# Attention's accumulator banks: a ring of four for the maxima and of two for the scores, in place of two rings of three

## The chip, the cores and the metric

One NeuronCore of a Trainium2 chip runs the whole program in one launch. The time is device microseconds (us) from launch to end, taken as the median over runs of the same kernel. Five engines run side by side, each through its own list of instructions in order, and wait for each other through semaphores: PE multiplies matrices, ACT applies functions, DVE and POOL work on vectors, SP issues transfers. PE writes its products into eight accumulator banks (the tensor `ps`, banks 0 to 7), which ACT and DVE read.

## The reference, cut to what matters

Two transformer layers over x of 1 x 2048 x 256 with a context of 1 x 1601 x 192; 16 heads of 16 columns. Each layer is a cross attention and a small mixture of experts. The attention of either layer:

```python
q = (x_normed @ Wq + bq)                  # 2048 x 256, 16 heads
k, v = ctx @ Wk + bk, ctx @ Wv + bv       # 1601 x 256
attn = softmax(einsum('bhqd,bhkd->bhqk', q, k) * HEAD_DIM ** -0.5)
x = x + einsum('bhqk,bhkd->bhqd', attn, v) @ Wo + bo
```

Behind the first attention stand a gated layer of 8 experts with a capacity of 100 tokens, behind the second one with 8 experts that choose 512 tokens each. The softmax needs the maximum over all 1601 keys of each query and head.

## The kernel before, in words

**Blocks and units.** The 2048 queries are worked on in blocks of 512, four per layer, so 8 blocks `vb` over both layers. A block has four groups `g` of four heads. A unit `u` is one group of one block: 32 units. The 1601 keys are cut into 13 tiles `kt` of 128 (the last has 65). One pass of a unit over one tile is called a step here: 32 x 13 = 416 steps.

**What a step does.** Each score, 128 keys by 512 queries for one head, is a product on PE (`score`, L872: four matmuls in four column tiles, side by side) into a bank of `ps`. ACT turns it into probabilities (`probabilities`, L1206). When the four heads of a tile are done, `weigh` (L890) multiplies them by the values and adds up into bank 6 (`PVB`). The maximum is subtracted inside the product, through extra rows of the stacked queries; so it has to be known a unit ahead. For that PE multiplies queries by keys once more (`max_item`, L844: 128 queries by 401 keys, four matmuls side by side), 64 such items for each unit, and DVE reduces each to a column (`max_item` in the vector block, L1408). The items of unit `u + 1` (from tile 10 on, of `u + 2`) are spread over the steps of unit `u`: five in each step, four at tile 10 (`ITEMS`). When all 64 are in, DVE joins them (L1414), POOL splits the result in three parts (L619 to L623), PE turns them (`turn_max`, L856), ACT copies them and SP moves them into the query stack (`move_rows`, L427), where the first score of the next unit waits for them.

**The order on PE** is written out by hand in `unit` of the tensor block. With S0 to S3 for the scores of the four heads, M for one item of a maximum and W for `weigh` of the tile before, a step is

`S0 M S1 M W M S2 M S3 M`

and behind the last M stands, in 166 of the 416 steps, one piece of other work in bank 7 (`MISC`): transposes, projections, gates, key and value products of the second layer, or `turn_max`. In the last unit no maxima are left, and the order is `S0 S1 S2 W S3`. ACT runs a step's four exponentials in the order of the heads, with other copies between the second and the third; W waits for the fourth exponential of the tile before. DVE runs the reductions in the order of the items, with other vector work between them in some steps.

**Who waits for a bank.** Maxima have banks 0 to 2, scores banks 3 to 5 (`SCB = 3`). `bank_of(n)` gives the bank of the n-th item of a unit (64 maxima, 52 scores) and `ago`, how many items before its last user stands: 3 as a rule, but 2, 4, 2 and 4 for n = 3, 4, 5 and 6, as 64 and 52 both leave 1 when divided by 3 and the ring has to close at the unit's end. `max_item` on PE waits for the reduction `ago` items back (`s_mx`), `score` for the exponential `ago` scores back (`s_exp`).

**Around attention.** Ahead of unit 0, PE computes its 64 maxima and the first 14 of unit 1 alone, with the value products of layer 0 (L729) between the first of them. Behind the last unit follow the routing and the experts of the second layer, which the change doesn't touch.

Of the kernel before, what the change touches and what calls it, by code (L numbers as in the profile page):

```python
# [6 lines left out]
ACT = mybir.ActivationFunctionType  # L7
# [44 lines left out]
def build_two_layers(nc, x, ctx_768, L0_xattn_q_w, L0_xattn_q_b, L0_xattn_kv_w, L0_xattn_kv_b,  # L52
# [16 lines left out]
    MC = -(-M // 4)  # L69
    MSTART = [min(n * (MC - 1), M - MC) for n in range(4)]  # L70
    assert MSTART[3] + MC == M and all(b - a <= MC for a, b in zip(MSTART, MSTART[1:]))
    SCALE = HD ** -0.5
# [20 lines left out]
    assert sum(map(sum, ITEMS)) == 64  # L93
    AHEAD = sum(map(sum, ITEMS[TURN:]))

    def bank_of(n):


        return ((0, 1, 2, 1)[n] if n < 4 else (n - 4) % 3), {3: 2, 4: 4, 5: 2, 6: 4}.get(n, 3)


    VFIRST = 6
    SEED = 6.245059194660779e18
# [20 lines left out]
    def rows(kt):  # L124
        return P if kt < KT - 1 else LAST
# [7 lines left out]
    with ExitStack() as ctx:  # L133
        def sb(name, shape, dt=F32):
            return ctx.enter_context(nc.sbuf_tensor(name, shape, dt))

        def sem(name):
            return ctx.enter_context(nc.semaphore(name))

        ps = ctx.enter_context(nc.psum_tensor("ps", [P, 8, 512], F32))  # L140
        MISC = 7
        PVB = 6
        SCB = 3


        xs = sb("x_resident", [P, NT, C])
# [3 lines left out]
        probs = big[:, :].rearrange("p (s j q) -> p s j q", s=2, j=4)  # L150
# [26 lines left out]
        mpart = sb("max_of_chunks", [P, 2, 16, 4])  # L177
# [113 lines left out]
        s_mx = sem("max_reduced")  # L291
# [6 lines left out]
        s_exp = sem("probs_ready")  # L298
# [396 lines left out]
        def _(pe):  # L695
            pe.wait_ge(s_const, 1)
            pe.wait_ge(s_ctx, 32)
            for c, cw in ((0, P), (1, CK1)):
                for b, (k0, kn) in enumerate(KB):
                    for kt in range(4 * b, min(4 * b + 4, KT)):  # L700
                        r = rows(kt)
# [129 lines left out]
            mx_free = Count()  # L831

            def max_item(vb, g, n):

                j, t, chunk = n // 16, n // 4 % 4, n % 4
                h = 4 * g + j
                bank, ago = bank_of(n)
                mx_free.next()
                if mx_free.n > ago:
                    pe.wait_ge(s_mx, mx_free.now() - ago)  # L840
                q0 = (vb & 1) * (H * 512) + h * 512 + t * P
                m0 = MSTART[chunk]
                for c0 in range(0, P, COLS):
                    ins = pe.matmul(ps[c0:c0 + COLS, bank, 0:MC], Qs[0:MAXROW, q0 + c0:q0 + c0 + COLS],  # L844
                                    ks[0:MAXROW, h, m0:m0 + MC], start=True, stop=True, tile_position=(0, c0))
                ins.then_inc(s_mxmm, 1)
# [13 lines left out]
            sc_free = Count()  # L860

            def score(vb, g, kt, j):
                r = rows(kt)
                h = 4 * g + j
                bank, ago = bank_of(4 * kt + j)
                sc_free.next()
                if sc_free.n > ago:
                    pe.wait_ge(s_exp, sc_free.now() - ago)
                q0 = (vb & 1) * (H * 512) + h * 512
                for c0 in range(0, r, COLS):  # L870
                    c1 = min(c0 + COLS, r)
                    ins = pe.matmul(ps[c0:c1, SCB + bank, :], ks[0:ROWS, h, kt * P + c0:kt * P + c1],  # L872
                                    Qs[0:ROWS, q0:q0 + 512], start=True, stop=True, tile_position=(0, c0))
                ins.then_inc(s_sc, 1)
# [55 lines left out]
            def unit(u):  # L930
# [5 lines left out]
                def items(place):  # L936
                    nonlocal n
                    v = u + 1 if kt < TURN else u + 2
                    if v < NU:
                        for _ in range(ITEMS[kt][place]):  # L940
                            max_item(v // G, v % G, n)
                            n += 1

                for kt in range(KT):
# [4 lines left out]
                    if kt == 0:  # L949
                        pe.wait_ge(s_mrow, 48 * (u + 1))  # L950
                    score(vb, g, kt, 0)
                    items(0)
                    score(vb, g, kt, 1)
                    items(1)
                    if kt > 0:
                        if not more:
                            score(vb, g, kt, 2)
                        weigh(u, kt - 1)
                    else:
                        if u > 0:  # L960
                            weigh(u - 1, KT - 1)
# [57 lines left out]
            for n in range(64):  # L1019
                max_item(0, 0, n)  # L1020
                if n % 4 == 0 and n // 4 + VFIRST < KT:
                    value_tile(n // 4 + VFIRST)
            stack_ready(0, 1)
            for n in range(AHEAD):
                max_item(0, 1, n)
                if n == 5:
                    turn_max(0)
# [65 lines left out]
            for e in range(E):  # L1093
# [3 lines left out]
                for f in range(NF):  # L1097
                    n = e * NF + f
# [28 lines left out]
        def _(act):  # L1127
# [71 lines left out]
            def probabilities(kt, j, par):  # L1199
                r = rows(kt)  # L1200
                act.wait_ge(s_sc, sc_seen.next())
                if j == 0:
                    pv_free.next()
                    if pv_free.waits():
                        act.wait_ge(s_pv, pv_free.now())
                act.activation(probs[0:r, par, j, :], ps[0:r, SCB + bank_of(4 * kt + j)[0], :], ACT.Exp, scale=SCALE).then_inc(s_exp, 1)  # L1206

            o2 = Count()

# [4 lines left out]
            def unit(u):  # L1214
                vb, g = u // G, u % G
                more = u + 1 < NU
                for kt in range(KT):
                    par = (KT * u + kt) % 2
                    for j in range(2):
                        probabilities(kt, j, par)  # L1220
# [27 lines left out]
                    for j in range(2, 4):  # L1248
                        probabilities(kt, j, par)
# [52 lines left out]
        def _(dve):  # L1302
# [101 lines left out]
            def max_item(u, n):  # L1404
                if n == 0 and u >= 2:
                    dve.wait_ge(s_mp, u - 1)
                dve.wait_ge(s_mxmm, mxmm.next())
                dve.tensor_reduce(mpart[:, u % 2, n // 4, n % 4:n % 4 + 1], ps[:, bank_of(n)[0], 0:MC],  # L1408
                                  AX.X, ALU.max).then_inc(s_mx, 1)
                own_mx.next()  # L1410

# [29 lines left out]
            def unit(u):  # L1441
# [3 lines left out]
                for kt in range(KT):  # L1445
# [4 lines left out]
                    for place in range(5):  # L1450
# [45 lines left out]
                        if v < NU:  # L1496
                            for _ in range(ITEMS[kt][place]):
                                max_item(v, n)
                                n += 1
# [18 lines left out]
            for n in range(64):  # L1518
                max_item(0, n)
            join_max(0)  # L1520
            for n in range(AHEAD):
                max_item(1, n)
# [141 lines left out]
```

## Time and profile before

| | |
|---|---|
| time, median of 3 runs | 1749.67 us (1749.38 to 1750.71) |
| the profiled execution: time | 1753.15 us |
| the profiled execution: span of the program | 1751.4 us |
| mean granted clock of PE | 0.947 |
| busy: PE, DVE, ACT, POOL | 1607.5, 1250.0, 1013.6, 330.2 us |
| first score to last | 117.1 to 1414.5 us |

A busy engine isn't one at its peak here: PE's matmuls overlap each other (four column tiles work side by side), so a group of four that follows another starts before that one ended, and what counts is the distance between starts. PE is one engine for the matmuls and one row, PEld, for the loads of weights ahead of them; a wait of PEld may lie under a matmul that still runs. Consecutive instructions of one line are merged in the rows of the timeline ("x4").

### The profile page before, as it was taken

The page shows a single profiled execution, that of the slowest core. Times are in us where ns is not written, and L with a number is a line of the kernel's source. Part 1 is how long each engine was busy: PE and PEld are TensorE (multiplying, and loading weights), DVE is VectorE, ACT ScalarE, POOL GpSimd, SP SyncE. Part 2 cuts the span into 40 slices and gives each one's busy share as a digit, 9 for nine tenths or more (in the row PEclk, how much of TensorE's full clock was granted, in tenths as well). Part 3 has the DMA queues.
Part 4 walks back from the last instruction along what each step waited for, and adds up shares of the span by engine and source line. Part 5 has one row for each costly group of instructions (what it writes and reads, how often), then busy time and mean ns, then how long its engine had stood idle before and what let it go on. Part 6 is the DMA issues. An engine that isn't in the chain of part 4 may idle for free.

```text
span 1751.4 us, 49490 instructions
## 1 busy us (share of the span) xinstructions
PE 1607.5 (92%) x21412; PEld 736.0 (42%) x21412; DVE 1250.0 (71%) x2768; ACT 1013.6 (58%) x1936; POOL 330.2 (19%) x625
## 2 busy tenths in 40 slices
PE   5699999999999999999999999999999952799997
PEld 2334344343434443444343434434443321466665
DVE  3298888888888888988888889898989317322211
ACT  3127777676777667766777677777767740122221
POOL 5002000220232014112201220032001010242432
PEclk8569999999999999999999999999999975799999
DMA  6940200020002002221210020002000022043531
GB/s 134 137 81 2 51 26 20 2 57 3 21 2 63 3 5 49 48 40 32 53 20 3 14 52 19 2 32 51 3 15 15 2 69 76 25 124 95 130 88 21
DMA packets 58898, 73.71 MB, mean 42 GB/s; under 512 B 8554, under 2 KB 51441, under 8 KB 58546
## 3 DMA queue, kind: packets, MB, share of 16 engines
q1 hardware_dynamic: 52536, 62.15, 15.4%
q0 software_dynamic: 6144, 8.39, 2.7%
q8 instruction: 168, 2.75, 0.7%
q14 instruction: 50, 0.41, 0.1%
HBM read 50.47 MB, written 19.66 MB: 40 GB/s over the span
## 4 chain that ended last, share of the span: by engine, by line
PE 82%; DVE 8%; ACT 3%; issue 3%; DMA 1%; POOL 1%; SPq 1%; POOLq 0%; DVEq 0%
PE ps L844 19%; PE ps L890 19%; PE ps L872 19%; PE ps L1102 6%; PE ps L1121 6%; PE ps L709 6%; DVE max_of_chunks L1408 5%; ACT probs_or_context L1206 3%; PE ps L729 1%; PE ps L750 1%; DMA query_stack<-max_rows 1%; PE ps L900 1%; SPq L427 1%; PE ps L907 1%; POOL x_normed L590 1%
## 5 line engine op out<-in xcount | busy, mean ns | idle before, releaser
L1408 DVE TENSOR_REDUCE max_of_chunks<-ps 128x1 f32<-128x401 f32 x2048 | 1047.5, 567 | 186.6 <-PE ps L844 172.3
L1206 ACT ACTIVATE probs_or_context<-ps 128x512 f32<-128x512 f32 (+1 forms) x1664 | 880.0, 597 | 369.3 <-PE ps L872 364.7
L844 PE MATMUL ps<-key_stack,query_stack 96*32 96x401 bf16 x8192 | 734.1, 344 | 24.7 <-issue 14.8
L872 PE MATMUL ps<-query_stack,key_stack 99*32 99x512 bf16 x6528 | 652.9, 382 | 15.1 <-ACT probs_or_context L1206 9.9
L890 PE MATMUL ps<-probs_or_context,values_and_ones 128*32 128x512 f32 (+1 forms) x3328 | 438.8, 599 | 0.9 <-ACT probs_or_context L1206 0.7
L844 PEld LDWEIGHTS ps<-key_stack,query_stack 96*32 96x32 bf16 x8192 | 227.4, 96 | 411.6 <-DVE max_of_chunks L1408 277.3
L872 PEld LDWEIGHTS ps<-query_stack,key_stack 99*32 99x32 bf16 x6528 | 186.0, 97 | 262.0 <-ACT probs_or_context L1206 102.6
L619 POOL TENSOR_TENSOR max_parts<-zero_column,max_work 128x16 bf16<-128x16 f32 x32 | 7.0, 218 | 861.0 <-DVE max_work L1414 861.0
L1102 PE MATMUL ps<-query_stack,key_stack 128*128 128x512 f32 x256 | 115.8, 607 | 0.7 <-ACT query_stack L1292 0.7
L1121 PE MATMUL ps<-key_stack 128*128 128x256 f32 x512 | 113.5, 380 | 0.0
L1297 ACT ACTIVATE key_stack<-ps,bias_columns 128x512 f32<-128x512 f32 x64 | 44.0, 687 | 119.0 <-PE ps L1102 119.0
L890 PEld LDWEIGHTS ps<-probs_or_context,values_and_ones 128*32 128x32 f32 (+1 forms) x3328 | 88.0, 109 | 54.9 <-ACT probs_or_context L1206 2.4
L1121 PEld LDWEIGHTS ps<-key_stack 128*128 128x128 f32 x512 | 96.2, 190 | 13.4 <-issue 1.0
L1630 DVE TENSOR_TENSOR query_stack<-ps,query_stack 128x256 f32<-128x256 f32 x32 | 13.6, 424 | 118.4 <-PE ps L1121 118.4
L681 POOL DMA_INDIRECT out_dram<-query_stack,slot_tokens x32 | 50.4, 1574 | 152.9 <-DVE query_stack L1634 152.9
L590 POOL TENSOR_SCALAR x_normed<-x_resident,ln_mean_var,ln_work 128x256 f32<-128x256 f32 x64 | 77.6, 1225 | 1.8
L1102 PEld LDWEIGHTS ps<-query_stack,key_stack 128*128 128x128 f32 x256 | 49.2, 194 | 57.9 <-issue 56.4
L1292 ACT ACTIVATE query_stack<-ps 128x512 f32<-128x512 f32 x16 | 8.8, 596 | 103.2 <-PE ps L1089 103.2
L570 POOL TENSOR_TENSOR parts<-rest_of_high_part,parts 128x512 bf16<-128x512 f32 (+1 forms) x24 | 26.2, 1092 | 208.3 <-ACT parts L1188 208.3
L1603 DVE TENSOR_SCALAR values_and_ones<-iota_row,values_and_ones 128x128 bf16<-128x128 bf16 x128 | 22.3, 255 | 50.0 <-PE ps L1074 50.0
L750 PE MATMUL ps<-identity,x_normed 128*128 128x128 f32 x128 | 22.5, 304 | 29.3 <-POOL x_normed L590 21.6
L1421 DVE COPY attn_T<-ps 128x512 f32<-128x512 f32 x32 | 21.8, 681 | 35.2 <-PE ps L890 35.2
(167 smaller groups left out, 797.5 us busy)
## 6 DMA issues: line engine op xcount, KB each, us to landing
key_stack<-in_L_ffn_W_dram SPq DMA_DIRECT2D x16, 1024.0 KB, 8.5
query_stack<-q_parts_scratch SPq DMA_DIRECT2D x48, 256.0 KB, 4.3
key_stack<-k_parts_scratch SPq DMA_DIRECT2D x48, 200.1 KB, 5.0
q_parts_scratch<-parts SPq DMA_DIRECT2D x24, 256.0 KB, 2.8
k_parts_scratch<-key_stack SPq DMA_DIRECT2D x2, 1200.8 KB, 11.2
k_parts_scratch<-parts SPq DMA_DIRECT2D x9, 256.0 KB, 3.0
out_dram<-x_resident SPq DMA_DIRECT2D x4, 512.0 KB, 3.1
normed_tokens_scratch<-x_normed SPq DMA_DIRECT2D x4, 512.0 KB, 4.2
```

The costliest lines, as they stand in the source:

```text
L590: ins = pool.tensor_scalar(xn[:, t, :], xs[:, 4 * b + t, :], mv[:, w, t, 0:1], y[:, t:t + 1], ALU.subtract, ALU.mult)
L681: pool.indirect_dma_start(out=out_rows, out_offset=bass.IndirectOffsetOnAxis(ap=ids[:, e, a:a + 1], axis=0), in_=og[s][:, a, :], in_offset ...
L709: ins = pe.matmul(out[c0:c1], lhsT[:, c0:c1], rhs, tile_position=(0, c0), **flags)
L750: ins = pe.transpose(ps[:, bank, t * P:(t + 1) * P], xn[:, t, c * P:(c + 1) * P], ident[:, :])
L844: ins = pe.matmul(ps[c0:c0 + COLS, bank, 0:MC], Qs[0:MAXROW, q0 + c0:q0 + c0 + COLS], ks[0:MAXROW, h, m0:m0 + MC], start=True, stop=True, ...
L872: ins = pe.matmul(ps[c0:c1, SCB + bank, :], ks[0:ROWS, h, kt * P + c0:kt * P + c1], Qs[0:ROWS, q0:q0 + 512], start=True, stop=True, tile_p ...
L890: ins = pe.matmul(ps[32 * j:32 * j + 32, PVB, :], vv[0:r, v0:v0 + 32], probs[0:r, par, j, :], start=(kt == 0), stop=(kt == KT - 1), tile_p ...
L1102: ins = pe.matmul(ps[:, 4 + n % 4, :], w1[s][:, kc, f * P:(f + 1) * P], xgT[:, kc, :], start=(kc == 0), stop=(kc == NC - 1))
L1121: ins = pe.matmul(ps[:, a, 0:C], hid[:, f, a * P:(a + 1) * P], w2[s][:, f, :], start=(f == 0), stop=(f == NF - 1))
L1206: act.activation(probs[0:r, par, j, :], ps[0:r, SCB + bank_of(4 * kt + j)[0], :], ACT.Exp, scale=SCALE).then_inc(s_exp, 1)
L1297: act.activation(hid[:, f, :], ps[:, 4 + (e * NF + f) % 4, :], ACT.Gelu, bias=b1c[:, e, f:f + 1]).then_inc(s_hid, 1)
L1408: dve.tensor_reduce(mpart[:, u % 2, n // 4, n % 4:n % 4 + 1], ps[:, bank_of(n)[0], 0:MC], AX.X, ALU.max).then_inc(s_mx, 1)
```

## The change

No instruction is added, removed or moved on any engine; PE's products go to other banks and wait for other counts. Maxima now use banks 0 to 3 in turn and wait for the reduction four items back. Scores use banks 4 and 5 in turn (`SCB = MXB = 4`) and wait for the exponential two scores back. 64 is a multiple of 4 and 52 of 2, so the exceptions at the start of a unit go.

```diff
-    def bank_of(n):
-
-
-        return ((0, 1, 2, 1)[n] if n < 4 else (n - 4) % 3), {3: 2, 4: 4, 5: 2, 6: 4}.get(n, 3)
-
+
+    MXB = 4
+    SCN = 2
...
-        SCB = 3
+        SCB = MXB
...
-                bank, ago = bank_of(n)
+                bank = n % MXB
                 mx_free.next()
-                if mx_free.n > ago:
-                    pe.wait_ge(s_mx, mx_free.now() - ago)
+                if mx_free.n > MXB:
+                    pe.wait_ge(s_mx, mx_free.now() - MXB)
...
-                bank, ago = bank_of(4 * kt + j)
+                bank = j % SCN
                 sc_free.next()
-                if sc_free.n > ago:
-                    pe.wait_ge(s_exp, sc_free.now() - ago)
+                if sc_free.n > SCN:
+                    pe.wait_ge(s_exp, sc_free.now() - SCN)
...
-                act.activation(probs[0:r, par, j, :], ps[0:r, SCB + bank_of(4 * kt + j)[0], :], ACT.Exp, scale=SCALE).then_inc(s_exp, 1)
+                act.activation(probs[0:r, par, j, :], ps[0:r, SCB + j % SCN, :], ACT.Exp, scale=SCALE).then_inc(s_exp, 1)
...
-                dve.tensor_reduce(mpart[:, u % 2, n // 4, n % 4:n % 4 + 1], ps[:, bank_of(n)[0], 0:MC],
+                dve.tensor_reduce(mpart[:, u % 2, n // 4, n % 4:n % 4 + 1], ps[:, n % MXB, 0:MC],
```

## Rows read from the trace of the kernel before

**Rows 1.** The chain that ended last, share of the span by engine.

```profile
PE 82%; DVE 8%; ACT 3%; issue 3%; DMA 1%; POOL 1%; SPq 1%; POOLq 0%; DVEq 0%
```

**Rows 2.** Timeline of two plain steps: start us, us, engine, line, [idle before].

```profile
1090.95 6.33 DVE L1408 TENSOR_REDUCE max_of_chunks<-ps 128x1 f32<-128x401 f32 x12
...
1092.31 1.06 PE L890 MATMUL ps<-probs_or_context,values_and_ones 128*32 128x512 f32 x8
...
1093.19 0.36 PE L844 MATMUL ps<-key_stack,query_stack 96*32 96x401 bf16 x4
...
1093.37 0.40 PE L872 MATMUL ps<-query_stack,key_stack 99*32 99x512 bf16 x4
...
1093.58 0.35 PE L844 MATMUL ps<-key_stack,query_stack 96*32 96x401 bf16 x4
...
1093.81 2.07 ACT L1206 ACTIVATE probs_or_context<-ps 128x512 f32<-128x512 f32 x4 [0.57 <-PE ps L872]
...
1094.15 0.40 PE L872 MATMUL ps<-query_stack,key_stack 99*32 99x512 bf16 x4
...
1094.54 0.40 PE L872 MATMUL ps<-query_stack,key_stack 99*32 99x512 bf16 x4
...
1094.94 1.06 PE L890 MATMUL ps<-probs_or_context,values_and_ones 128*32 128x512 f32 x8
```

**Rows 3.** Groups by line in the stretch of attention, 117 to 1416 us.

```profile
L1408 DVE TENSOR_REDUCE max_of_chunks<-ps 128x1 f32<-128x401 f32 x1973 | 1010.3, 567 | 152.0 <-PE ps L844 138.0
L1206 ACT ACTIVATE probs_or_context<-ps 128x512 f32<-128x512 f32 x1536 | 817.2, 598 | 351.0 <-PE ps L872 346.6
```

**Rows 4.** Timeline of tiles 0 and 1 of unit 23, where a score waits for an exponential.

```profile
1071.24 2.19 ACT L1206 ACTIVATE probs_or_context<-ps 128x512 f32<-128x512 f32 x4 [0.58 <-PE ps L872]
...
1071.58 0.40 PE L872 MATMUL ps<-query_stack,key_stack 99*32 99x512 bf16 x4
...
1072.38 0.40 PE L872 MATMUL ps<-query_stack,key_stack 99*32 99x512 bf16 x4 [0.22 <-ACT probs_or_context L1206]
```

**Rows 5.** Timeline of tile 10 of unit 24, where a maximum waits for a reduction.

```profile
1138.32 0.68 DVE L1439 TENSOR_TENSOR x_resident<-ps,x_resident 128x512 f32<-128x512 f32 x1
...
1139.65 2.08 DVE L1408 TENSOR_REDUCE max_of_chunks<-ps 128x1 f32<-128x401 f32 x4
1139.75 0.40 PE L872 MATMUL ps<-query_stack,key_stack 99*32 99x512 bf16 x4
...
1140.75 0.35 PE L844 MATMUL ps<-key_stack,query_stack 96*32 96x401 bf16 x4 [0.60 <-DVE max_of_chunks L1408]
```

**Rows 6.** Waits from 117 to 1416 us: us in total, times, longest.

```profile
PEld ps L844 <- DVE max_of_chunks L1408: 253.5, 651, 1.5
...
PEld ps L872 <- ACT probs_or_context L1206: 102.6, 281, 1.2
...
PEld ps L872 <- DMA query_stack<-max_rows: 8.6, 8, 2.2
...
PE ps L750 <- DVE attn_tokens L1427: 7.0, 7, 1.0
```

**Rows 7.** Timeline of two steps of the last unit, without maxima.

```profile
1400.37 0.40 PE L872 MATMUL ps<-query_stack,key_stack 99*32 99x512 bf16 x4 [0.27 <-ACT probs_or_context L1206]
...
1402.55 0.40 PE L872 MATMUL ps<-query_stack,key_stack 99*32 99x512 bf16 x4 [0.27 <-ACT probs_or_context L1206]
```

**Rows 8.** Timeline ahead of unit 0, one round of maxima and a value product.

```profile
76.50 1.73 PE L844 MATMUL ps<-key_stack,query_stack 96*32 96x401 bf16 x16
...
77.70 0.11 PEld L844 LDWEIGHTS ps<-key_stack,query_stack 96*32 96x32 bf16 x4 [0.74 <-DVE max_of_chunks L1408]
```

**Rows 9.** Windows, us: each engine's busy time, then PE's granted clock, DMA share, GB/s.

```profile
100.00:117.00 17.00, 15.92 (x142) 3.86 (x138) 16.67 (x36) 0.27 (x1) 3.82 (x9) 0.50 0.23 60
117.00:1374.00 1257.00, 1228.32 (x19420) 518.65 (x19420) 1100.77 (x2332) 897.69 (x1734) 206.35 (x470) 1.00 0.11 24
...
1400.00:1410.00 10.00, 8.65 (x112) 2.70 (x112) 0.00 (x0) 9.54 (x20) 0.00 (x0) 1.00 0.01 2
```

## The prediction

> **What bounds the kernel now.** I read the chain of waits first: PE holds 82% of it [rows 1], and 1298 of the 1751 us lie between the first and the last score, the only stretch that the change touches besides the 50 us ahead of it. So the question is what spaces PE's groups there. In a plain step (nothing behind the last M) the starts are W 1092.31, M 1093.19, S2 1093.37, M 1093.58 and so on to the next W at 1094.94 [rows 2]: a W takes 0.86 to 0.88 us of PE, an M 0.17, an S 0.22, and W + 5 M + 4 S = 0.86 + 0.87 + 0.88 = 2.61 us, against 2.63 measured. Going through all step starts, 250 of 416 steps have nothing behind the last M, and their median is 2.61: there PE is at its own limit.
>
> DVE is close behind. Reductions follow each other every 0.50 us when nothing holds them up (four in 2.08 us, the last lasting 0.57 [rows 5]), five make 2.45 to 2.5; paced by PE, twelve take 6.33 [rows 2]. ACT has most room: exponentials every 0.49 us (four in 2.07 [rows 2]), 1.96 a step, and 351 us of waiting for scores in the stretch [rows 3].
>
> The Trainium skill, TensorEngine Tiling (Array Packing), section PSUM Bottleneck, has it that after a fourfold gain by tiling the reading of the accumulators may become the bound; by that rule the step would be DVE's. In plain steps the trace differs by a little, 2.5 us against 2.61; it has a rival below.
>
> But there is a second loop of the same length. S2 starts at 1093.37, its exponential at 1093.81 (0.44 later), the fourth of that tile ends 0.49 + 0.60 later at 1094.90, and W of the next step, which waits for it, starts at 1094.94 [rows 2]; W 0.86 and M 0.17 lead to the next S2. 0.44 + 0.49 + 0.60 + 0.05 + 0.86 + 0.17 = 2.61. The fourth exponential is ready at the very moment W wants it. **Whatever puts more between that exponential and W lengthens every step.**
>
> **The ring of two, cost.** S1 now waits for the exponential two scores back, the fourth of the tile before, the same that W waits for. So S1 can't stand at 1094.54 as now, but at 1094.90 + 0.05 = 1094.95, and W one S and one M later, at 1095.34 instead of 1094.94. (S0 waits for the third exponential: 1093.81 + 0.49 + 0.60 + 0.05 = 1094.95 less 0.49, 1094.46, 0.31 late; with S0 and M this gives 1094.85 for S1, so the fourth one decides.) The loop becomes 2.61 + 0.39 = 3.00 us. S2 and S3 wait for exponentials that began before W and ended long ago. The price can be seen in the trace: with `bank_of`, n = 5, S1 of tile 1, has `ago` 2, and there S1 starts at 1072.38 where S0's 1071.58 plus 0.39 would be 1071.97, held by ACT (whose fourth ends at 1071.24 + 0.49 + 0.60 = 1072.33) [rows 4]. That is 0.41 late, and the release costs 0.05. Over the 31 full units it makes 13 us already paid.
>
> How many steps pay:
> - A step that follows 0.56 us or more of other work on PE pays nothing, as that work stands between S3 and S0 and covers 0.39: 135 steps.
> - With maxima behind a step with nothing extra: 236, less the 31 at tile 1 that pay today: 205 x 0.39 = 80.0 us.
> - Behind `turn_max`, a slot of 0.27 us: 30 x (0.39 - 0.27) = 3.6 us.
> - Last unit, `S0 S1 S2 W S3`: a step takes 1402.55 - 1400.37 = 2.18 us [rows 7]. With two banks S2 waits for S0's exponential, which comes behind the fourth one of the tile before: from the start of that fourth, 0.49 to S0's exponential, 0.60 to its end, 0.05 to S2, then 0.22 and 0.86 to S3 and 0.44 to the next fourth: 2.66. 11 steps x 0.48 = 5.2 us.
>
> Sum 88.8 us slower.
>
> **The ring of four, gain.** PE's loads wait 651 times and 253.5 us for reductions [rows 6], but most of that lies under a W that still runs. Going through the starts of the maxima groups and taking off the slot of the group ahead leaves 37.8 us by which 562 of them start late, in steps where DVE has work of another kind. The largest are at tile 10, where n = 3 waits for the reduction just two back: M at 1140.75, though S2 before it started at 1139.75 and takes 0.22, behind an addition of 0.68 us and a join on DVE [rows 5]; 11.8 us over the units at that tile. A fourth bank lets DVE be another 0.5 us behind, and a step of 3.00 us leaves DVE 0.5 us for its other work. I count 33 us given back, and leave 5 where DVE itself waits (the copy of bank 6, the division). The cover of the reductions is then this slack; gone again, it costs the 33.
>
> **Ahead of unit 0**: in seven rounds of four maxima and a value product the fourth M waits for a reduction, at 77.70 where three slots of 0.33 behind 76.50 make 77.49 [rows 8]; a fourth bank takes that away: 7 x 0.21 = 1.5 us. Behind the rounds DVE sets the pace and nothing changes.
>
> **Waits that shrink by themselves.** S0 waits 8 times, 8.6 us, for the moved rows of maxima [rows 6]; steps 11 and 12 get longer, and the chain through POOL, ACT and SP doesn't: half, 4 us back. Of the 7.0 us in which transposes wait for DVE's division [rows 6] I take 1.5, as DVE is less far behind. In the other direction, SP's and POOL's queues issue the same things at later times and are not waited for more.
>
> Sum: 88.8 - 33 - 1.5 - 4 - 1.5 = **48.8 us slower**. The profiled execution took 1753.15 us, which gives 1802.0; it stood 3.5 above the median of 1749.67, and against that the prediction is 1798.5 us.
>
> **Bounds.** Per step the ring costs 0.33 (a late DVE hides part) to 0.45 (each wait costs another 0.05 of restart): 240 steps, 14 us either way. The give-back lies between 20 and 38: +13 or -5. The last unit will leave PE idle 0.9 us of 2.66; its clock stays full at 0.44 idle of 2.18 [rows 7, 9] and was never seen at more idle inside attention. Half clock would make its step PE's own 2 x 1.74 = 3.48, so 0 to 9 us, taken as 0, being nearer the row of 2.18. Together 1779 to 1822.
>
> **Rivals.**
> - *The give-back fails* (0.10). DVE now idles while PE stands before S1 and is late with the next insert all the same, so M still waits. Against it: 0.5 us of slack per plain step. It decides if DVE's other work falls in the same third of the step as the wait. 1798.5 + 33 = 1831.5 us.
> - *PE's clock falls* (0.03). PE idles 0.39 in each 3.00 us; if that brings half clock (1.2 instead of 2.4 GHz) in a tenth of the steps, 40 x (5.2 - 3.0) = 88 us on top, 1887. Against it: 1.00 from 117 to 1374 us, and 1.00 in the last unit with more idle than that; the half clock appears at 0.50 ahead of unit 0, where DVE lets PE do one M per 0.5 us [rows 9]. The Trainium skill, TensorE: Matmul & The Clock Gate, section on psum-queue depth-cycling, describes a kernel whose small pauses between groups, by cycling through the accumulator banks, made the clock swing; by that rule this rival would be the forecast. The row of the last unit speaks against it here, its clock being full with longer pauses.
> - *DVE is the bound, and the fourth bank wins* (0.04). If the loop through W had slack in truth, because the waits of W are met early and rows 2 show a chance meeting, S1 would find its exponential ready. It decides if the fourth exponential ends 1.18 us behind S2's start (three slots of S and M) and not 1.53. Then only the gains stand: 1749.7 - 34.5 - 5.5 = 1709.7 us. For it: 37.8 us of real waits for DVE. Against it: ACT's times in rows 2 and the 0.41 of rows 4, which is this very wait.
> - *No change* (0.03): the new waits are met everywhere but where `bank_of` waits as hard today, and gains and losses cancel: 1750. It would need the loss at 0.15 instead of 0.39 per step, and no row has that.
>
> **The numbers.** The forecast has 0.80, with 1779 to 1822; the rivals outside hold 0.20, so that is the range. About 0.2% is what a measurement of this kernel can tell from no change. Slower by more: 0.80 + 0.10 + 0.03 = 0.93; same 0.03; faster 0.04.
>
> **What the profile would show.** W to W in plain steps 3.00 us instead of 2.61; 2.6 in steps behind a transpose or projection; PE's waits on exponentials at S0 and S1, some 240 times; waits of M for reductions mostly gone as late starts, also at tile 10; the last unit at 2.66 a step; first maxima to first score 1.5 us shorter; the granted clock at 1.00 through attention. The prediction is wrong if plain steps stay at 2.61, if they take over 3.1, or if M still starts late in steps with other work on DVE.

## The result, and the profile after

The changed kernel takes 1799.87 us in the median of four runs (1795.05 to 1801.17), the kernel before 1749.53; the ratio is 1.0281, with a 95% interval from 1.0262 to 1.0301. It is slower by 50 us. The profiled execution of the change has a span of 1798.7 us, 47.3 more than before. Of all runs reported here one was slow, the second of the four of e2 below (1812.6 us, with a mean granted clock of 0.913 where the others have 0.950), and its ratio leaves it out.

In the chain of waits PE has lost 7 points of its share, and ACT has gained 6 (before: [rows 1]):

```profile
PE 75%; ACT 9%; DVE 8%; issue 4%; POOL 2%; DMA 1%; SPq 0%; POOLq 0%; DVEq 0%
```

Two plain steps of unit 23 in the timeline of the change (lines have moved up by two; L870 is a score, L888 is W, L842 a maximum), to be read beside [rows 2]:

```profile
1116.59 0.39 PE L870 MATMUL ps<-query_stack,key_stack 99*32 99x512 bf16 x4
...
1116.63 2.19 ACT L1204 ACTIVATE probs_or_context<-ps 128x512 f32<-128x512 f32 x4 [0.83 <-PE ps L870]
1116.80 0.34 PE L842 MATMUL ps<-key_stack,query_stack 96*32 96x401 bf16 x4
...
1117.29 0.40 PE L870 MATMUL ps<-query_stack,key_stack 99*32 99x512 bf16 x4
...
1117.51 0.34 PE L842 MATMUL ps<-key_stack,query_stack 96*32 96x401 bf16 x4
...
1117.77 0.40 PE L870 MATMUL ps<-query_stack,key_stack 99*32 99x512 bf16 x4
...
1118.00 0.35 PE L842 MATMUL ps<-key_stack,query_stack 96*32 96x401 bf16 x4
...
1118.17 1.03 PE L888 MATMUL ps<-probs_or_context,values_and_ones 128*32 128x512 f32 x8
...
1119.03 0.34 PE L842 MATMUL ps<-key_stack,query_stack 96*32 96x401 bf16 x4
...
1119.43 2.56 DVE L1406 TENSOR_REDUCE max_of_chunks<-ps 128x1 f32<-128x401 f32 x5 [0.46 <-PE ps L842]
...
1121.19 1.03 PE L888 MATMUL ps<-probs_or_context,values_and_ones 128*32 128x512 f32 x8
```

W to W is now 3.02 us, where it was 2.63. The third exponential of the tile starts at 1116.63 and ends 0.60 later, at 1117.23; S0, which could stand at 1116.97, starts at 1117.29. The fourth ends at 1116.63 + 0.49 + 0.60 = 1117.72, and S1 starts at 1117.77. Only then come M and W, 0.40 later. DVE, which ran without a pause in [rows 2], now stands idle 0.46 us in each plain step. The waits in attention, beside [rows 6]:

```profile
PEld ps L870 <- ACT probs_or_context L1204: 350.6, 876, 1.2
...
PEld ps L842 <- DVE max_of_chunks L1406: 101.7, 327, 0.4
...
PE ps L748 <- DVE attn_tokens L1425: 7.1, 7, 1.0
PEld ps L870 <- DMA query_stack<-max_rows: 6.7, 7, 1.9
```

Scores wait three times as often, for 350.6 instead of 102.6 us; maxima wait half as often. In the last unit, beside [rows 7], a step goes from one S2 to the next in 1456.56 - 1453.89 = 2.67 us (read from W to W, as S0 and S1 are merged in these rows):

```profile
1453.89 1.03 PE L888 MATMUL ps<-probs_or_context,values_and_ones 128*32 128x512 f32 x8
...
1456.56 1.04 PE L888 MATMUL ps<-probs_or_context,values_and_ones 128*32 128x512 f32 x8
```

Ahead of unit 0, beside [rows 8], no maximum of a round of four waits for a reduction any more; the four groups stand 0.33 us apart:

```profile
79.34 1.20 PE L842 MATMUL ps<-key_stack,query_stack 96*32 96x401 bf16 x12
...
79.65 0.16 PEld L842 LDWEIGHTS ps<-key_stack,query_stack 96*32 96x32 bf16 x4 [0.18 <-issue]
...
79.98 0.16 PEld L842 LDWEIGHTS ps<-key_stack,query_stack 96*32 96x32 bf16 x4 [0.18 <-issue]
```

The windows, beside [rows 9], show the clock full from 120 to 1421 us and in the later steps of the last unit:

```profile
120.00:1421.00 1301.00, 1246.34 (x19384) 513.69 (x19380) 1100.32 (x2326) 917.95 (x1733) 205.39 (x471) 1.00 0.11 24
1448.00:1460.00 12.00, 9.62 (x112) 2.69 (x112) 0.00 (x0) 9.99 (x19) 0.00 (x0) 1.00 0.00 1
```

Between them it was not full. Within 2 us behind a pause of 1.41 us, in which the first score of the last unit waits for the moved rows, PE runs at half clock for 6.8 us:

```profile
1428.90 0.62 PE L870 MATMUL ps<-query_stack,key_stack 99*32 99x512 bf16 x8 [1.41 <-DMA query_stack<-max_rows]
```

```profile
1430.60:1437.40 6.80, 6.32 (x40) 1.68 (x36) 1.23 (x3) 3.75 (x7) 0.00 (x0) 0.50 0.00 0
```

The kernel before has the same at the same place, behind a pause of 1.69 us, in a stretch that the windows of [rows 9] step over:

```profile
1383.43 1.02 PE L872 MATMUL ps<-query_stack,key_stack 99*32 99x512 bf16 x8 [1.69 <-DMA query_stack<-max_rows]
```

```profile
1383.50:1390.30 6.80, 6.47 (x45) 1.61 (x48) 0.69 (x1) 3.75 (x7) 0.00 (x0) 0.50 0.00 0
```

So it is not the change's work. It can be priced from traces without it: tiles 0 and 1 of the last unit take 7.4 us in the change and 5.7 in e1 (below), 7.8 in the kernel before and 5.1 in e4, so some 2 us in the one and 3 in the other.

**Where the time went**, from the step starts of both traces. The 238 plain steps that have nothing behind the last M (without the last unit) take 711.2 us instead of 640.2: 71.0 more. The 30 steps with `turn_attn`, where DVE was latest before, take 101.8 instead of 115.1, the 31 with `turn_max` 94.7 instead of 96.8, all others together 7.7 less. The last unit takes 37.6 instead of 32.2. First score to last W: 1351.8 instead of 1298.5, so 53.3 more. The first score stands at 114.7 instead of 117.1, 2.4 less, and from the last W to the end it is 332.2 instead of 335.8, 3.6 less: 53.3 - 2.4 - 3.6 = 47.3, the difference of the spans.

### The profile page after: what moved, and what is told of

It reads as the page before. It is cut to its first block, busy times and chain, and to the rows that moved or that the text cites. A ratio compares the mean times of both kernels' runs of the same rounds, so it can differ in the third digit from the quotient of the medians.

```text
span 1798.7 us, 49490 instructions
## 1 busy us (share of the span) xinstructions
PE 1625.7 (90%) x21412; PEld 731.6 (41%) x21412; DVE 1252.0 (70%) x2768; ACT 1037.1 (58%) x1936; POOL 329.0 (18%) x625
## 4 chain that ended last, share of the span: by engine, by line
PE 75%; ACT 9%; DVE 8%; issue 4%; POOL 2%; DMA 1%; SPq 0%; POOLq 0%; DVEq 0%
PE ps L870 19%; PE ps L888 19%; PE ps L842 14%; ACT probs_or_context L1204 8%; PE ps L1100 6%; PE ps L1119 6%; PE ps L707 6%; DVE max_of_chunks L1406 5%; PE ps L727 1%; PE ps L748 1%; PE ps L898 1%; PE ps L905 1%; POOL x_normed L588 1%; PE ps L1087 0%; DMA query_stack<-max_rows 0%
## 5 line engine op out<-in xcount | busy, mean ns | idle before, releaser
L1204 ACT ACTIVATE probs_or_context<-ps 128x512 f32<-128x512 f32 (+1 forms) x1664 | 903.2, 594 | 399.0 <-PE ps L870 391.0
L842 PE MATMUL ps<-key_stack,query_stack 96*32 96x401 bf16 x8192 | 737.8, 343 | 15.5 <-issue 15.2
L870 PE MATMUL ps<-query_stack,key_stack 99*32 99x512 bf16 x6528 | 657.3, 385 | 49.5 <-ACT probs_or_context L1204 19.4
L888 PE MATMUL ps<-probs_or_context,values_and_ones 128*32 128x512 f32 (+1 forms) x3328 | 437.8, 593 | 0.7 <-ACT probs_or_context L1204 0.7
L870 PEld LDWEIGHTS ps<-query_stack,key_stack 99*32 99x32 bf16 x6528 | 179.5, 96 | 474.0 <-ACT probs_or_context L1204 354.4
L842 PEld LDWEIGHTS ps<-key_stack,query_stack 96*32 96x32 bf16 x8192 | 228.2, 97 | 235.1 <-DVE max_of_chunks L1406 120.1
L888 PEld LDWEIGHTS ps<-probs_or_context,values_and_ones 128*32 128x32 f32 (+1 forms) x3328 | 106.5, 111 | 64.1 <-ACT probs_or_context L1204 1.4
L679 POOL DMA_INDIRECT out_dram<-query_stack,slot_tokens x32 | 50.3, 1573 | 152.9 <-DVE query_stack L1632 152.9
```

Of the source, the lines that this page charges most:

```text
L679: pool.indirect_dma_start(out=out_rows, out_offset=bass.IndirectOffsetOnAxis(ap=ids[:, e, a:a + 1], axis=0), in_=og[s][:, a, :], in_offset ...
L888: ins = pe.matmul(ps[32 * j:32 * j + 32, PVB, :], vv[0:r, v0:v0 + 32], probs[0:r, par, j, :], start=(kt == 0), stop=(kt == KT - 1), tile_p ...
L1204: act.activation(probs[0:r, par, j, :], ps[0:r, SCB + j % SCN, :], ACT.Exp, scale=SCALE).then_inc(s_exp, 1)
```

## The experiments

Each was run on one chip with the kernel before; the ratios are to that.

**e1, the ring of two alone.** The kernel before with scores in banks 3 and 4 (ACT reads there), maxima as they were:

```diff
-                bank, ago = bank_of(4 * kt + j)
+                bank, ago = j % 2, 2
```

> The kernel before with one part of the change: scores in a ring of two (banks 3 and 4), maxima left in their ring of three. Theory L (the loop: S2, its exponential, the fourth exponential, S1, M, W, M): plain steps 3.00 us, and a step of that length hides DVE's other work by itself, so the fourth bank for maxima was worth little: only some 7 us more than the changed kernel, and its 2.4 us ahead of unit 0, so about 1809 us (1804 to 1815). Rival A (the sum as I predicted it: the fourth bank gives 33 us back and the ring of two costs 89): 1834 us, with M starting late at tile 10 as before.

1810.0 us, ratio 1.0365 (1.0348 to 1.0382). Plain steps are 3.01, as in the change. First score to last W takes 1356.3 us, 4.5 more than in the change, and the first score stands 1.7 later; by the ratios the change is 15 us faster, by the two profiled executions 6. So the fourth bank for maxima gives 6 to 15 us on top of the ring of two, not 33. The longer step gives DVE the time by itself. Theory L holds, rival A falls.

**e2, a maximum ahead of S1.** The changed kernel, with two lines of PE's order swapped:

```diff
-                    score(vb, g, kt, 1)
                     items(1)
+                    score(vb, g, kt, 1)
```

> The changed kernel with the second M moved ahead of S1 on PE (S0 M M S1 W M S2 M S3 M); banks and waits as in the change. Theory L: only S1 stands between the fourth exponential and W, and the third exponential through S0 M M S1 becomes the binding one; the loop is 2.90 us instead of 3.01, 236 steps make 25 us less: 1775 us (1768 to 1782). Rival B (two banks are too few for four scores in a step, wherever they stand): no change, 1800 us.

1782.1 us, ratio 1.0199 (1.0179 to 1.0220). The same banks and the same number of waits, and 14 us less by the ratios, 18 by the medians. PE in its timeline, a plain step:

```profile
1104.81 0.40 PE L870 MATMUL ps<-query_stack,key_stack 99*32 99x512 bf16 x4
1105.04 0.52 PE L842 MATMUL ps<-key_stack,query_stack 96*32 96x401 bf16 x8
1105.38 0.39 PE L870 MATMUL ps<-query_stack,key_stack 99*32 99x512 bf16 x4
1105.60 1.03 PE L888 MATMUL ps<-probs_or_context,values_and_ones 128*32 128x512 f32 x8
...
1108.52 1.03 PE L888 MATMUL ps<-probs_or_context,values_and_ones 128*32 128x512 f32 x8
```

W to W is 2.92 us. S1 follows two maxima without a wait: S0 and the third exponential set the step now, as the sum of 2.90 had it. The time is just above the range given; first score to last W is 22.0 us shorter than in the change, 25 were expected, and the rest lies behind attention, where this execution took 334.8 us against 332.2.

**e3, W straight behind S1.** The changed kernel with PE's order M S0 M S1 W S2 M S3 M M:

```diff
+                    items(0)
                     if kt == 0:
                         pe.wait_ge(s_mrow, 48 * (u + 1))
                     score(vb, g, kt, 0)
-                    items(0)
+                    items(1)
                     score(vb, g, kt, 1)
-                    items(1)
...
-                    items(2)
                     if kt == 0 or more:
                         score(vb, g, kt, 2)
-                    items(3)
+                    items(2)
                     score(vb, g, kt, 3)
+                    items(3)
                     items(4)
```

> The changed kernel with PE's order M S0 M S1 W S2 M S3 M M, so that the loop holds nothing but S1, W and S2 (the moved rows are waited for behind the first M). Theory L: 0.05 + 0.22 + 0.86 + 0.44 + 0.49 + 0.60 = 2.66 us a plain step, which is near PE's own 2.61, with the fourth maxima bank carrying DVE through the stretch of PE without an M: 75 to 80 us less than the changed kernel, about 1722 us (1715 to 1735), faster than the kernel before. Rival B: 1800 us or more. Rival C (DVE runs dry while PE does S1 W S2, 1.3 us without an M): plain steps of 2.9, 1780 us.

1748.5 us, ratio 1.0003 (0.9989 to 1.0017): the whole loss is back with nothing but another order, but 26 us of what was expected are missing. The plain step is as theory L says: W at 1080.63 and at 1083.29, 2.66 us. What is missing stands at tile 10, here that of unit 24 in its timeline:

```profile
1132.44 0.57 DVE L1406 TENSOR_REDUCE max_of_chunks<-ps 128x1 f32<-128x401 f32 x1
...
1133.04 0.22 DVE L1412 TENSOR_REDUCE max_work<-max_of_chunks 128x16 f32<-128x64 f32 x1
...
1133.34 0.22 POOL L617 TENSOR_TENSOR max_parts<-zero_column,max_work 128x16 bf16<-128x16 f32 x1 [39.95 <-DVE max_work L1412]
...
1134.52 0.22 POOL L621 TENSOR_TENSOR max_parts<-zero_column,max_work 128x16 bf16<-128x16 f32 x1
...
1134.88 0.23 PE L854 MATMUL ps<-identity_bf,max_parts 128*32 128x128 bf16 x2 [1.01 <-POOL max_parts L621]
```

DVE's last reduction, its join (L1412) and POOL's five steps make 2.4 us, and PE has only four maxima at this tile; `turn_max` (L854) waits 1.01 us, and everything behind it on PE too: tile 10 takes 3.70 us here. None of the three theories had this.

**e4, rings of three without exceptions.** The kernel before, with the bank counted over the whole program:

```diff
-                bank, ago = bank_of(n)
                 mx_free.next()
+                bank, ago = (mx_free.n - 1) % 3, 3
```

and the same for the scores.

> The kernel before with both rings of three counted over the whole program, without the exceptions at a unit's start (always three back). Theory L: S1 at tile 1 no longer waits for the fourth exponential (0.41 in 31 units), but the DVE work that the units' starts wait for remains and takes most of the place: 5 to 10 us less, 1742 us (1737 to 1747). Rival D (the exceptions are what the change took away, and their waits of 13 us and 12 us go fully): 1725 us.

1745.6 us, ratio 0.9996 (0.9984 to 1.0008): no difference that can be measured, neither the 7 us expected nor rival D's 24. At tile 10 of unit 24, where [rows 5] have M 0.78 us late, M comes earlier, and the wait has moved:

```profile
1139.34 0.40 PE L872 MATMUL ps<-query_stack,key_stack 99*32 99x512 bf16 x4
...
1139.86 0.35 PE L844 MATMUL ps<-key_stack,query_stack 96*32 96x401 bf16 x4
...
1140.94 0.23 PE L856 MATMUL ps<-identity_bf,max_parts 128*32 128x128 bf16 x2 [0.51 <-POOL max_parts L623]
```

M is 0.30 late instead of 0.78, and `turn_max` waits 0.51 for POOL. The tile takes 3.46 us, as before. So the exception at n = 3 costs nothing by itself: behind it stands the chain through POOL, which ends at the same time. Nor does the one at n = 5, S1 of tile 1: S1 starts 0.40 us behind S0 there instead of 0.79 (mean over the units), but the M behind it then waits for its reduction, and the 30 steps with `turn_attn` take 115.1 us in both kernels.

**e5 and e5b, half of each exponential** (the probabilities of the other half of the queries are left out), in the changed kernel and in the one before:

```diff
+                w = 512 if sc_seen.n <= 8 else 256
-                act.activation(probs[0:r, par, j, :], ps[0:r, SCB + j % SCN, :], ACT.Exp, scale=SCALE).then_inc(s_exp, 1)
+                act.activation(probs[0:r, par, j, 0:w], ps[0:r, SCB + j % SCN, 0:w], ACT.Exp, scale=SCALE).then_inc(s_exp, 1)
```

> The changed kernel with exponentials over 256 of the 512 queries (all but the first eight), so the probabilities of the other half are left as they are. Theory L: exponentials follow each other in about 0.28 us and end 0.38 after their start (estimate: 0.38 for a copy of 256 columns in the trace before), the loop through the fourth exponential is 0.44 + 0.28 + 0.38 + 0.05 + 0.39 + 1.03 = 2.57, under PE's 2.61; S0's wait leaves 2.69. So the whole loss goes and with the fourth maxima bank the time is below the kernel before: 1717 us (1710 to 1730). Rival P (the loss is PE's own: restarts of its loads behind each wait, or a count of banks): 1780 us or more.

> The same cut of the exponentials in the kernel before (probabilities of half of the queries left out). Theory L: plain steps are at PE's 2.61 and stay there, only the waits of S1 at tile 1 and the last unit get shorter: 1740 us (1735 to 1745). Rival P: as much less as in the changed kernel, some 20 us or more.

The changed kernel drops by 72 us to 1727.4, ratio 0.9869 (0.9846 to 0.9892); the one before by 11 to 1738.1, ratio 0.9931 (0.9910 to 0.9952). ACT has 1.96 us of work in a step of 3.0, and still the change hangs on how long one exponential takes. The plain step is 2.70, the sum for S0's wait, here in the timeline: S2 at 1069.16, its exponential 0.44 later, and S0 waits for its end.

```profile
1069.16 0.39 PE L870 MATMUL ps<-query_stack,key_stack 99*32 99x512 bf16 x4
...
1069.60 1.67 ACT L1205 ACTIVATE probs_or_context<-ps 128x256 f32<-128x256 f32 x4 [1.04 <-PE ps L870]
...
1070.04 0.10 PEld L870 LDWEIGHTS ps<-query_stack,key_stack 99*32 99x32 bf16 x4 [0.38 <-ACT probs_or_context L1205]
```

The time is 10 us above the expected 1717, inside its range. The 31 steps with `turn_max` together lie 10 us above 2.70 each, most of all in a group 0, where one takes 3.37. That these are the missing 10, as in e3, is argued; no run shows it.

**e7 and e6, half of each reduction** (over 200 of the 401 keys), in the changed kernel and in the one before:

```diff
-                dve.tensor_reduce(mpart[:, u % 2, n // 4, n % 4:n % 4 + 1], ps[:, n % MXB, 0:MC],
+                dve.tensor_reduce(mpart[:, u % 2, n // 4, n % 4:n % 4 + 1], ps[:, n % MXB, 0:200],
```

> The changed kernel with DVE's reductions over 200 of the 401 keys (the maxima of the rest are left out). Theory L: DVE is nowhere in the loop of a plain step, which stays at 3.01; what goes is 6 us ahead of unit 0, where DVE sets the pace, and 5 at tile 10: 1789 us (1784 to 1796). Rival E (DVE is the bound in the changed kernel too, as it was late before): 30 us less or more, 1765.

> The same cut of the reductions in the kernel before (maxima over the rest of the keys left out). It shows what DVE costs there: the 37.8 us of late maxima go, some of tile 10's into the wait of turn_max for POOL, and 6 us ahead of unit 0: 1708 us (1700 to 1720). If DVE's lateness costs nothing by itself (W and S1 would wait for the exponentials anyway): 1740.

The changed kernel: 1787.6, ratio 1.0222 (1.0198 to 1.0245), 11 us less; the one before: 1703.6, ratio 0.9737 (0.9715 to 0.9759), 45 us less. Plain steps of the change stay at 3.01. Between the profiled executions, the first score comes 6.6 us earlier in the change, and first score to last W takes 7.8 less; in the kernel before it is 8.9 and 36.8. So DVE's pace cost some 37 us behind the first score before, and little in the change. Rival E falls.

**e10 and e12, `turn_max` later.** The wait behind POOL was found in e3 and e4; here `turn_max` goes from the end of tile 10 to tile 11, ahead of S1, once in e3's kernel and once in e4's:

```diff
+                    if kt == TURN + 1 and more:
+                        turn_max(u + 1)
                     score(vb, g, kt, 1)
...
-                    if kt == TURN and more:
-                        turn_max(u + 1)
```

> The kernel of e3_w_behind_s1 with turn_max moved from the end of tile 10 to tile 11, behind its second M and ahead of S1. In e3 turn_max waits up to 1.0 us for POOL's split of the joined maxima, and everything on PE stands behind it. Theory J (what e3 lacks against its 1722 us is this chain from DVE's join through POOL): 18 us of waits mostly go, 0.1 a unit comes back in the loop: 14 us less than e3, 1734 us (1728 to 1740), faster than the kernel before by 0.8%. Rival C (DVE running dry in the stretch without an M is what e3 lacks): no change, 1747.

> The kernel of e4_rings_of_three (both rings three back everywhere) with the same move of turn_max to tile 11, ahead of S1. Theory J: in e4 the wait at tile 10 moved from M to turn_max, so taking turn_max away from there lets it go: 9.7 us of waits for POOL, 1738 us (1733 to 1743). Rival D' (DVE's lateness itself sets tile 10): as e4, 1746.

e10: 1735.3 us, ratio 0.9921 (0.9904 to 0.9938), the first version that beats both kernels. e12: 1741.0, ratio 0.9955 (0.9940 to 0.9969). e10 is 13 us under e3, where 14 were forecast; e12 is 5 us under e4 by the medians and 7 by the ratios, within its range. In the waits of e10 this chain is small now:

```profile
PE ps L854 <- POOL max_parts L621: 1.7, 7, 0.2
```

In e3 it was 18.2 us in 29 waits. That settles half of the 26 us that e3 lacked. The other half stays open: tile 1 takes 3.53 us and tile 3 2.85 in e3 and in e10, more than PE's own 3.29 and 2.61, both behind other work on DVE (the copy of bank 6 and the division), but no run took these two away.

## Why the prediction was right, and where not

1798.5 us were predicted, with 1779 to 1822, and 1799.9 measured.

- **The loop through the fourth exponential** was right in mechanism and size: 3.00 predicted, 3.01 to 3.02 measured, with S1 at the predicted place, 0.05 behind the exponential's end. e3 moved it by changing nothing but what it holds, to 2.66 against a sum of 2.66. In e2 and e5 the loop through the third exponential and S0, which the prediction named as the shorter one, takes over: 2.92 and 2.70 us against sums of 2.90 and 2.69. The last unit came at 2.67 against 2.66.
- **88.8 and 33 were each mis-sized, and cancel.** The groups' late starts for exponentials grew by about 103 us (from 39.6 to 142.9, slot by slot, `turn_max` counted in), and those for reductions and W fell by 52. A late start at tile 12, where three matmuls make a score and the slots differ, goes to one or the other; some 7 us of both terms are of that kind. The net is 51.4, of the 53.3 more from first score to last W, against a predicted 50.3 (88.8 - 33 - 4 - 1.5). So the cost was 14 us too small and the gain 19 too small: that the time came within 1.4 us is in part luck. The upper bound of 1822 isn't the sum of its terms either: 14 and 13 on top of 1798.5 give 1825.5, and 9 more for the clock.
- **The step that failed is the fourth bank's gain.** The prediction put the 33 us under the ring of four. e1 has no fourth bank, and there the late starts for reductions and W fall by 43 of the 52: the bank itself is worth 6 to 15 us, of which some 2 lie ahead of unit 0. What gave the time back is the longer step, in which DVE has 0.5 us of slack; the prediction named this as the cover and still put the price on the bank. Had someone taken the ring of two for granted and asked what four banks bring, the answer of 33 would have been wrong.
- **Tile 10 was put down to the wrong cause.** The prediction took the exception n = 3 for the largest wait. e4 removes it and gains nothing, as `turn_max` then waits for the join and POOL instead; e10 and e12 show that this chain is what costs. In the change `turn_max` still waits 0.44 us for POOL at unit 24. The 13 us that S1 of tile 1 was said to pay already were no loss either, as e4 shows.
- **Ahead of unit 0** 1.5 us were predicted and 2.4 came between these two traces. The size was right: the first score stands at 116.0 to 117.3 us in the five traces with three banks and whole reductions (the kernel before, e1, e4, e5b, e12; mean 116.7) and at 114.7 to 115.8 in the five with four (the change, e2, e3, e5, e10; mean 115.2). Of the waits that were to shrink by themselves, those for moved rows gave 2 instead of 4 us (8.6 to 6.7 at the loads) and those for the division nothing (7.0, then 7.1) instead of 1.5.
- **The rivals.** The give-back did not fail, and a time unchanged is far outside the measured interval. PE's clock stayed at 1.00 from 120 to 1421 us; its fall at the start of the last unit stands in both kernels, and the prediction, which took the last unit's clock from a window of ten us, had overlooked it. The Trainium skill, TensorE: Matmul & The Clock Gate, section on psum-queue depth-cycling, describes small pauses between groups that make the clock swing; here 0.4 us in every 3.0, and 0.9 in every 2.67 of the last unit's later steps (both counted as the step less PE's slots), left it full, and the fall came behind a single pause of 1.4 us. Of DVE as the bound, e7 shows the contrary, in plain steps.

The Trainium skill, Perfetto Trace Analysis, section Matmuls, advises to let independent groups rotate through different banks so that reading one overlaps the next group's matmuls. The trace agrees in the direction, 2.63 against 3.02 us with one bank less for the scores; e3 shows that the order of the groups buys it back without a bank.

## What to carry to other kernels

To price a smaller ring, write down the loop that runs through the reader: start of the product, reader's start, its end, release, and every group that stands on PE between the released one and the next time round. The cost is the growth of that loop over the engine's own step, and only in steps where no other work covers it; the busy shares of the engines say nothing of it. Before giving a gain to the resource that was added, ask whether the loss on the other side gives it already. And when a wait is removed and the time stays, look for the next wait that ends at the same moment, here that of `turn_max` behind M.

## What was not expected of the hardware

Behind the value products DVE sets the pace ahead of unit 0, and cutting its reductions brought the first score forward by 8.9 us in the kernel before and 6.6 in the changed one. The last 49 distances between maxima there make 24.4 us before and 15.0 in e6; at half clock, with a slot of 0.33 us each [rows 8], PE would have needed 16.2. It was faster, as its granted clock, at 0.50 from 100 to 117 us before [rows 9], was full there in e6:

```profile
100.00:107.00 7.00, 6.00 (x90) 2.11 (x88) 6.59 (x25) 0.27 (x1) 2.74 (x8) 1.00 0.56 145
```

In five of the twelve traces the clock fell to half for 6.8 to 10.2 us within attention (its first 10 us aside): the kernel before, the change, e3, e6 and e12. Each time PE had stood still for 1.4 to 1.7 us in one piece, at most 2 us ahead of the fall, with the first score of a unit waiting for the moved rows. A pause alone doesn't settle it: in e4 one of 1.5 us and in e10 one of 1.6 were followed by no fall. So single executions of two kernels can differ by 2 or 3 us for this alone.

Behind the last W the same code took 332 to 336 us over twelve traces. In the changed kernel the clock stayed higher right there, 0.88 over 14.5 us against 0.57 over 14.4 before; e4, whose order of groups is that of the kernel before, took 332.0 us there, so these 3.6 us between the two profiled executions are not the change's work. That the clock makes all of them is not shown. Windows of the change and then of the kernel before:

```profile
1466.50:1481.00 14.50, 8.12 (x84) 3.64 (x84) 4.33 (x11) 3.96 (x4) 0.00 (x0) 0.88 0.49 161
```

```profile
1415.60:1430.00 14.40, 10.41 (x76) 4.84 (x80) 2.07 (x4) 3.96 (x4) 0.00 (x0) 0.57 0.45 146
```
